# The E x1 products of the block 1 sums moved from the front of each sum to its end

### Which function is being tuned?

```
x1  = block0(x)                                     # (4, 256, 1024)
att = einsum('bcn,bdn->bcd', x1, x1)
att_c = softmax(max(att) - att)                     # "E", 256 x 256 for a batch
feat_e = einsum('bcd,bdn->bcn', att_c, x1)          # the products of E and x1
att_s = softmax(einsum('bkn,bkm->bnm', fb, fc))     # 1024 x 1024 for a batch
fd = conv1x1(x1, wd, bd)
feat_p = einsum('bcm,bnm->bcn', fd, att_s)          # the products of FD and the turned pieces
out = (beta * feat_e + x1) + (alpha * feat_p + x1)
```

### Which lines change?

In every sum of block 1 but the last, the two steps with E and x1 come after the eight steps with FD and `land`, where they stood before them. The places and counts in `PE_ORDER` stay, so that the first two places of a sum now hold the steps of FD and `land` for t = 0 and 1, and its last two places the steps with E. The waits go with them: the wait for `landed` (the four turned tiles), for the first half of FD and for the free `sum_ps` stand at the first place, the wait for the turned E and for x1 at the ninth. The semaphore `x1_read` goes: XE and the writes of x1's parts wait for the end of the sum (`sum1_full`).

```diff
                     if b:
-                        sp.wait_ge(x1_read, b * CHUNKS)
+                        sp.wait_ge(sum1_full, sum_of(2, b - 1, CHUNKS - 1) + 1)
                     sp.dma_start_transpose(et[...], e_parts[...]).then_inc(e_turned, 16)
...
                     if b >= 2:
-                        act.wait_ge(x1_read, (b - 1) * CHUNKS)
+                        act.wait_ge(sum1_full, sum_of(2, b - 2, CHUNKS - 1) + 1)
...
                 width = QC // 2 if use == LAST_SUM else QC
-                for m in range(CH if block_no else 0):
+                def of_e(m, first, last_of_sum):
                     size = width if m else QC
                     if m == 0:
                         pe.wait_ge(e_turned, 16 * (b + 1))
                         x1_ready(b, c)
-                    if k:
+                    if k and first:
                         pe.wait_ge(sum_done[m], k)
                     for i in range(CH):
                         last = product(sum_ps[m][:, 0:size], e_of(m, i), x1_of(b, c, i, slice(0, size)),
-                                       i == 0, False)
-                    if m == CH - 1:
-                        last.then_inc(x1_read, 1)
+                                       first and i == 0, last_of_sum and i == CH - 1)
+                    if last_of_sum:
+                        last.then_inc(sum1_full if m else sum0_full, 1)
+                    return last
+
+                if use == LAST_SUM:
+                    of_e(0, True, False)
+                    yield
+                    of_e(1, True, False)
                     yield
...
                     for m in range(CH):
-                        if block_no == 0 and t == 0:
+                        if t == 0:
                             if k:
                                 pe.wait_ge(sum_done[m], k)
...
-                                       block_no == 0 and t == 0, t == NT - 1)
-                        if t == NT - 1:
+                                       t == 0, not block_no and t == NT - 1)
+                        if t == NT - 1 and not block_no:
                             last.then_inc(sum1_full if m else sum0_full, 1)
+                    yield
+                if block_no:
+                    of_e(0, False, True)
+                    yield
+                    of_e(1, False, True)
                     yield
```

More of the change, by code:

```diff
@@ L259, in dual_attention_kernel @@
         xn0_high, xn0_split = sem("xn0_high"), several("xn0_split", CHUNKS)
-        x_biased, x1_high, x1_read, base_made = sem("x_biased"), sem("x1_high"), sem("x1_read"), sem("base_made")
+        x_biased, x1_high, base_made = sem("x_biased"), sem("x1_high"), sem("base_made")
         x1_split = several("x1_split", CHUNKS)
```

### Where does the old version spend its time?

One profiled execution on the slowest core, in us unless ns is written; L12 is line 12 of the kernel. 1 busy time (PEld: TensorE's weight loads), 2 busy tenths in 40 slices (PEclk: granted clock), 3 DMA queues, 4 the chain that ended last, 5 costly groups with the idle time before them and its releaser, 6 DMA issues.

```text
span 398.5 us, 5718 instructions
## 1 busy us (share of the span) xinstructions
PE 385.1 (97%) x2046; PEld 199.1 (50%) x2046; DVE 295.0 (74%) x507; ACT 264.3 (66%) x401; POOL 47.3 (12%) x45
## 2 busy tenths in 40 slices
PE   7799999999999999999999999999999989999995
PEld 3455644446454544454565444454454544555444
DVE  5999997765897977558898858365769794989611
ACT  3436876777698765588696768448667687866700
POOL 2400131202000800100000300411000300000013
PEclk9999999999999999999999999999999999999999
DMA  7800637279036475652564527579345397275845
GB/s 244 317 2 0 136 77 158 54 165 154 0 81 158 94 156 113 115 105 53 131 136 106 132 54 158 129 136 191 52 97 114 98 213 163 59 151 125 179 123 184
DMA packets 159203, 48.93 MB, mean 123 GB/s; under 512 B 155940, under 2 KB 156904, under 8 KB 159176
## 3 DMA queue, kind: packets, MB, share of 16 engines
q1 hardware_dynamic: 157776, 44.51, 50.9%
q0 software_dynamic: 1248, 4.06, 2.9%
q10 hardware_dynamic: 152, 0.00, 0.0%
HBM read 5.58 MB, written 4.19 MB: 25 GB/s over the span
## 4 chain that ended last, share of the span: by engine, by line
PE 80%; DVE 10%; ACT 5%; issue 2%; POOL 1%; DMA 1%; SPq 0%; POOLq 0%; DVEq 0%; ACTq 0%
PE sum_ps L1045 13%; PE sum_ps L1047 13%; PE sum_ps L1046 13%; PE score_ps L1045 11%; PE score_ps L1047 10%; PE score_ps L1046 10%; PE score_ps L1180 3%; PE score_ps L1208 2%; DVE negmax L843 2%; DVE pieces L639 2%; PE score_ps L1287 1%; ACT exps L472 1%; DVE bn_raw L874 1%; DMA et<-e_parts 1%; PE score_ps L1194 1%
## 5 line engine op out<-in xcount | busy, mean ns | idle before, releaser
L639 DVE SCALAR_TENSOR_TENSOR pieces<-exps,recip,pieces 128x1024 f16<-128x1024 f32 x64 | 89.5, 1409 | 6.2 <-ACT pieces L484 5.9
L843 DVE TENSOR_REDUCE negmax<-score_ps 128x1 f32<-128x1024 f32 x64 | 77.8, 1216 | 15.0 <-PE score_ps L1180 8.2
L484 ACT ACTIVATE pieces<-exps,recip 128x1024 f16<-128x1024 f32 x64 | 72.1, 1138 | 17.5 <-DVE recip L851 14.2
L472 ACT ACTIVATE exps<-score_ps,negmax_s,block 128x1024 f32<-128x1024 f32 x32 | 38.3, 1198 | 22.9 <-DVE negmax_s L844 21.5
L472 ACT ACTIVATE exps<-score_ps,negmax_s,scales 128x1024 f32<-128x1024 f32 x32 | 38.3, 1198 | 18.8 <-DVE negmax_s L844 12.5
L1045 PE MATMUL score_ps<-xn_h,g_h 128*128 128x512 f16 x128 | 48.5, 379 | 0.3 <-DVE g_l L636 0.3
L1045 PE MATMUL sum_ps<-land,v_h 128*128 128x512 f16 x128 | 48.5, 379 | 0.0
L1047 PE MATMUL score_ps<-xn_h,g_l 128*128 128x512 f16 x128 | 48.5, 379 | 0.0
L1046 PE MATMUL score_ps<-xn_l,g_h 128*128 128x512 f16 x128 | 48.5, 379 | 0.0
L1047 PE MATMUL sum_ps<-land,v_l 128*128 128x512 f16 x128 | 48.5, 379 | 0.0
L1046 PE MATMUL sum_ps<-land,v_h 128*128 128x512 f16 x128 | 48.5, 379 | 0.0
(11 more groups left out here) (240 smaller groups left out, 688.6 us busy)
## 6 DMA issues: line engine op xcount, KB each, us to landing
x<-in_x_dram SPq DMA_DIRECT2D x8, 512.0 KB, 4.6
out_dram<-x POOLq DMA_DIRECT2D x15, 256.0 KB, 2.8
land<-pieces SPq DMA_TRANSPOSE x64, 3.8
x<-in_L_conv_wk_dram SPq DMA_DIRECT2D x1, 256.0 KB, 4.8
x<-in_L_conv_wq_dram SPq DMA_DIRECT2D x1, 256.0 KB, 5.1
x<-in_L_conv_wo_dram SPq DMA_DIRECT2D x1, 256.0 KB, 5.4
x<-in_L_conv_wv_dram SPq DMA_DIRECT2D x1, 256.0 KB, 5.7
land<-in_L_conv_wd_dram SPq DMA_DIRECT2D x1, 256.0 KB, 5.8
```

Of the source, the lines that this page charges most:

```text
L472: act.activation(exps[:, n % DEPTH, :], score_ps[s][:, :], ACT.Exp, bias=negmax_s[:, at], scale=unit_of(use), accum_out=rowsum[:, at]).the ...
L484: act.activation(pieces[:, n % DEPTH, 0, :], exps[:, n % DEPTH, :], ACT.Copy, scale=recip[:, n % RING:n % RING + 1]).then_inc(high_piece, 1)
L639: return dve.scalar_tensor_tensor(dst, src, scale, high_part, ALU.mult, ALU.subtract)
L843: link(dve.tensor_reduce(negmax[:, at], ps[:, :], AX.X, ALU.max, negate=True))
```

### How long did it take before?

| | before |
|---|---|
| median of 3 runs, us | 398.58 |
| profiled execution, its own time, us | 400.23 |
| its span in the profile, us | 398.5 |
| TensorE (PE) busy, us | 385.1 (97%) |
| VectorE (DVE) busy, us | 295.0 (74%) |
| ScalarE (ACT) busy, us | 264.3 (66%) |
| GpSimd (POOL) busy, us | 47.3 (12%) |
| PE's share of the chain that ended last | 80% |
| granted TensorE clock, mean | 1.0 |

### What did the forecast say?

TensorE was taken to bound the kernel; added waits of 3.2 + 8.6 + 2.3 + 1.6 + 1.2 + 0.3 = 17.2 us, less about 1 us coming back, led to a predicted 414.5 us, range 409 to 418 us.

### What happened to the run time?

Change in run time: +7.3%.

| | before | after |
|---|---|---|
| median, us | 398.9 (6 runs) | 429.03 (6 runs, 425.1 to 432.44) |
| ratio after to before | | 1.0733, 95% interval 1.0703 to 1.0762 |
| profiled execution, its own time, us | 400.23 | 428.57 |
| its span, us | 398.5 | 426.8 |
| TensorE busy, us | 385.1 | 392.8 |

The kernel is 30.1 us slower (429.03 - 398.9), where 16 were forecast, and the time lies outside the range. The executions of the changed kernel differ in their mean granted clock, from 0.963 to 0.983, and their times go with it; the ratio leaves out the longest of them.

What follows compares the result with a forecast made beforehand.

Steps and rivals of the forecast that it cites:

- TensorE bounds the kernel: Whole kernel: TensorE is busy for 97% of the span, and the change removes no matmul.
- the change swaps a wait for the turned E for a wait for the fourth turned tile: Fronts of block 1's sums: 2.5 us of waits for E go; waits for four turned tiles and FD come.
- the six sums that were forecast to lose: Added waits: O2.0.0 3.2 us, O2.0.1 8.6, O2.3.0 2.3, O2.2.0 1.6, O2.2.1 1.2, O2.1.0 0.3; sum 17.2 us.
- O2.1.1 was forecast to lose nothing: Front of O2.1.1: no added wait, by the same reading of tile landing against TensorE's arrival.
- TensorE waited almost only at these fronts: Kernel before: TensorE waits almost only where a sum of block 1 begins, twice, for turned E, 2.5 us in all.
- the later release of E's buffer costs some 0.3 us once: Ahead of O2.3.0: XE, held to the end of O2.2.1, adds some 0.3 us, within that sum's 2.3 us.
- only the turned tiles cost something at their new place: Fronts of block 1's sums: the wait for FD moves there too, but every priced loss comes from the fourth tile's landing.
- a wait costs its own length: Block 1's sums: losses are added wait lengths, 17.2 us in all, with no term for the clock.
- about 1 us comes back as VectorE and ScalarE catch up: During TensorE's new waits: VectorE and ScalarE catch up while it stands, returning about 1 us of the 17.2 us.
- the change takes away 1.83 us of waiting for E ahead of O2.2.0: Fronts of block 1's sums: two waits for the turned E, 2.5 us in all, are taken off.
- the forecast's term of 1.6: Front of O2.2.0: TensorE arrives at 327.93, the fourth tile lands near 329.5, a loss of 1.6 us.
- the forecast's own sum: Whole kernel: six losses sum to 17.2 us, about 1 us comes back; the stated time is 414.5 us.

### Why the kernel became slower, and where the forecast fell short

The main cause, shown by undoing it: the two steps with E and x1 at the front of a sum were the work that TensorE did while the sum's fourth tile was still on its way through VectorE and the DMA transpose. With the products of FD at the front TensorE stands still there. The six waits for turned tiles took 20.8 us, where the kernel before had 2.5 us of waits for the turned E and 0.36 us ahead of the last sum. With E and x1 put back at the front of O2.0.1 alone, the sum with the longest wait, the kernel took 417.14 us, with O2.0.0 alone 417.67 us, against 429.03 us with the whole change and 398.9 us before; with both put back it took 408.01 us, and with every sum put back, only the later release of E's and x1's buffers left, 398.81 us. Two further losses hang on the same move: a wait of 3.45 us for the second half of FD, and matmuls at half clock behind the waits, about 7.7 us.

How the longest wait comes about shows in the changed kernel's timeline of VectorE, the transposes' queue (SPq) and TensorE ahead of O2.0.1 (the second half of batch 0), whose fourth tile is the one of S2.0.7:

```profile
176.22 1.23 DVE L843 TENSOR_REDUCE negmax<-score_ps 128x1 f32<-128x1024 f32 x1 [1.04 <-PE score_ps L1047]
...
177.61 3.04 DVE L639 SCALAR_TENSOR_TENSOR pieces<-exps,recip,pieces 128x1024 f16<-128x1024 f32 x1
...
180.72 1.61 SPq L354 DMA_TRANSPOSE land<-pieces  x1
182.42 2.21 SPq L370 DMA_TRANSPOSE xt<-x_parts  x1
...
184.94 0.59 PE L1045 MATMUL sum_ps<-land,fd_h 128*128 128x512 f16 x1 [8.76 <-DMA land<-pieces]
```

VectorE itself waits for TensorE (1.04 us, for the scores of the tile S0.2.2, the last thing that TensorE makes ahead of the sum), takes their maximum, and only then makes the tile's low part, up to 180.65. The transpose goes out at 180.7, ahead of the one for x1 at 182.42, and lands 3.9 us later. The whole chain starts from TensorE's own work, so however late TensorE is, the wait is as long: the forecast reckoned 8.6 us from the trace before, and it was 8.76, 8.70 and 8.72 us in three kernels in which the sum began at 184.94, 176.66 and 181.86 us.

Point by point:

- That TensorE bounds the kernel, and that the change swaps a wait for the turned E for a wait for the fourth turned tile: held. The waits at the fronts come, by the forecast's terms with the waits of before added to them, to 3.9, 8.6, 0.3, 3.4, 1.2 and 2.3 us for the six sums that were forecast to lose, in order, 19.7 us together; they were 4.14, 8.76, 0.51, 2.81, 1.91 and 2.71 us, 20.8 us together. O2.1.1 was forecast to lose nothing, and has no wait. The forecast's remark that TensorE waited almost only at these fronts leaves out 5.7 us of waits in the first 100 us, which are the same in both kernels.
- That the later release of E's buffer costs some 0.3 us once: held. With it alone the kernel took 398.81 us, ratio 0.9982 with an interval across 1, and the transpose of E of batch 3 was held for about 0.3 us.
- That only the turned tiles cost something at their new place: this step failed. The forecast said that the wait for FD moves forward too, then priced it at nothing. The products of FD moved two steps ahead, and in O2.0.0 the fifth of them (t = 4) now asks for the second half of FD before VectorE has split it: 3.45 us. The kernel before already showed how late that half is, with 0.52 us of waiting for the same work of VectorE at a later matmul. With the E products of that sum moved to its middle, which gives the product for t = 4 its old place and leaves the first wait at 4.17 us, it was 0.52 us again.
- That a wait costs its own length: this step failed, and by the larger amount. The forecast has no term for the clock; the kernel before ran at a granted clock of 1.0, and its longest wait from 100 us on was 1.83 us. In the changed kernel the clock was at half, the 1.2 GHz level, behind four of the seven waits, for 36 matmuls, and each took 0.43 in place of 0.215 us: about 7.7 us, which is what the busy time grew by. With matmuls of no use put into three of the waits, the tiles landing when they did, the clock stayed at 1.0 there and the kernel took 424.74 us, 4.3 us less. The Trainium skill, TensorE: Matmul & The Clock Gate, "What's actually happening", says that the gate sets the rate by how busy TensorE has been lately, with 1.2 and 2.4 GHz as its levels; the traces agree, with 0.51 behind the empty wait of 8.76 us and 1.00 behind the same wait filled.
- That about 1 us comes back as VectorE and ScalarE catch up: this step failed. The waits at the fronts came out 1.1 us longer in all than the terms, and not shorter. When O2.0.0 or O2.0.1 was put back alone, the other waits stayed within 0.1 us of what they were; for the longest of them the timeline above shows why, as its chain starts from TensorE's own scores.
- That the change takes away 1.83 us of waiting for E ahead of O2.2.0: true of the profiled execution alone. There the turned E took 4.3 us to land; with the later release as the only change it took 2.8 us, and the wait was 0.17 us. So against an execution with the shorter wait this sum loses up to 1.7 us more than the forecast's term of 1.6, which fits the medians, as they lie 30.1 us apart and the profiled spans 28.3 us.
- The stated time lies 0.3 us below the forecast's own sum (398.6 + 17.2 - 1 = 414.8 us), which decides nothing here.

So the sum of 17.2 us less 1 should have been: 18.0 us more at the fronts of the sums, 2.9 us more for FD (3.45 - 0.52), and 7.7 us for the clock, 28.6 us against 28.3 us between the profiled spans. The forecast held 16 us of the 30 measured. Its terms for the turned tiles came out close; most of what it lacked are the two terms that it left out.

What stays open is which waits set off a stretch at half clock. A wait of 2.81 us did in one profiled execution and did not in another, waits of 2.90 us did not in two, and one of 2.73 us did; the wait of 3.45 us for FD did in two, and one of 3.46 us at the same place did not. The length of the stretch isn't fixed either: 8 matmuls behind the first wait of 4.14 us, 12 behind the same wait (4.16 and 4.17 us) in two other kernels; 12 behind the wait of 8.76 us, 8 behind the same wait at 8.70 us. With this the executions of the same kernel differ: the changed kernel's lie between 425.1 and 432.44 us with mean clocks of 0.983 and 0.963 at the two ends.

### What carries over to other kernels?

Before products are moved inside a sum, read for every operand of every product when it lands or is split, against the moment at which TensorE would now ask for it, not for the first product alone: the products that need the oldest data belong at the front, since they cover the way of the youngest. A wait whose chain starts from the waiting engine's own earlier work was not caught up here, so such waits are to be added in full. When a change opens waits of some microseconds in a TensorE that ran at full clock, add the matmuls at half clock behind them; here that was a quarter of the loss.

### What did the runs show of the hardware that was not expected?

- After waits of 4.14, 8.76 and 2.81 us the first matmul of the sum already ran at half rate (0.58 or 0.59 us, then 0.63), but after the wait of 3.45 us the first four ran at the full rate, and the half rate came with the fifth, 0.87 us after the restart (0.53, then 0.63 us). So the half rate can begin behind a wait as well as in it.
- Matmuls of no use were enough to keep the clock: 38 of them at 176.07 to 184.4 us held 1.00 through a wait that otherwise ended at 0.51.
- The low part of a tile took VectorE 3.04 us beside GpSimd's work on x1's low part (2.12 us in the same stretch), against 1.28 us as a rule; in the kernel before it was 3.04 us at the same place. No run took GpSimd's work away, so the link isn't shown.
